# A graph kernel's attention blocks written out instead of looped, and its 125-row and 111-row transfers each cut in two

## The edit

The outer loop over attention's blocks is gone: each engine's program holds all 25 blocks one behind the other. The inner loops over edge tiles stay. Transfers with 125 rows (x, `scr_eye`, tables A and B, the output) are issued as one of 112 and one of 13 rows, those with 111 rows (edge lists) as one of 96 and one of 15, and the 125 rows of `stage`, which become 25 rows of `cnt`, as 80 to 16 and 45 to 9. Waits count twice as much where two transfers stand for one. In the table stage ScalarE's copy of the inverse counts moves from the middle of one turn of its list to the start of the next.

```diff
+LOAD_ROWS = ((0, 96), (96, REAL_ROWS))
+ROW_PARTS = ((0, 112), (112, BLK))
+ROWS_A = 16
@@ index_tables, sync
             for tile, lst in ((e_src, src), (e_dst, dst)):
-                sp.dma_start(tile[0:REAL_ROWS, :], lst[0:REAL_ROWS * EL].rearrange("(q n) -> q n", n=EL)).then_inc(edges_in, 16)
+                for a, z in LOAD_ROWS:
+                    sp.dma_start(tile[a:z, :], lst[a * EL:z * EL].rearrange("(q n) -> q n", n=EL)).then_inc(edges_in, 16)
...
-            sp.dma_start(T.x1[:, :, :], x.rearrange("(b n) f -> n b f", b=NBLK)).then_inc(loaded, 16)
+            for a, z in ROW_PARTS:
+                sp.dma_start(T.x1[a:z, :, :], x.rearrange("(b n) f -> n b f", b=NBLK)[a:z, :, :]).then_inc(loaded, 16)
...
-            sp.dma_start(scr_eye.rearrange("(k p) n -> p k n", p=BLK), eye[:, :, :]).then_inc(eye_out, 16)
+            for a, z in ROW_PARTS:
+                sp.dma_start(scr_eye.rearrange("(k p) n -> p k n", p=BLK)[a:z, :, :], eye[a:z, :, :]).then_inc(eye_out, 16)
@@ attention
         def blocks(eng, body):
-            body(0, -1)
-            with eng.Fori(0, TURNS_A, 1) as t:
-                t = bounded(t, 0, TURNS_A - 1)
-                for v in range(BPT):
-                    body(t, v)
+            for v in range(-1, TURNS_A * BPT):
+                body(0, v)
@@ attention, sync
-                    sp.dma_start(cnt[u * WIN:(u + 1) * WIN, (v + 1) % 2, :], stage[0:WM, w % 2, 0:SW]).then_inc(stage_out[w % 2], 16)
+                    sp.dma_start(cnt[u * WIN:u * WIN + ROWS_A, (v + 1) % 2, :], stage[0:ROWS_A * SBLK, w % 2, 0:SW]).then_inc(stage_out[w % 2], 16)
+                    sp.dma_start(cnt[u * WIN + ROWS_A:(u + 1) * WIN, (v + 1) % 2, :], stage[ROWS_A * SBLK:WM, w % 2, 0:SW]).then_inc(stage_out[w % 2], 16)
...
-                sp.dma_start(table_a[rows, :].rearrange("(b p) h -> p b h", p=BLK), a_st[:, g % NB, 0:len(blks), :]).then_inc(a_out[g % NB], 16)
+                for p0, p1 in ROW_PARTS:
+                    sp.dma_start(table_a[rows, :].rearrange("(b p) h -> p b h", p=BLK)[p0:p1, :, :], a_st[p0:p1, g % NB, 0:len(blks), :]).then_inc(a_out[g % NB], 16)
...
@@ attention, scalar: the loop over the tables
             for c in range(CH + 3):
+                if 2 <= c <= DCUTS + 1:
+                    a, z = some_nodes(c - 2)
+                    act.wait_ge(edges_summed, c - 1)
+                    act.activation(T.inv.rearrange("p (w m) -> p m w", m=WIN)[:, a:z, :],
+                                   psD[:, 0:(z - a) * NWIN].rearrange("p (m w) -> p m w", w=NWIN), ACT.Copy).then_inc(edges_read, 1)
...
-                if 1 <= c <= DCUTS:
-                    a, z = some_nodes(c - 1)
-                    act.wait_ge(edges_summed, c)
-                    act.activation(T.inv.rearrange("p (w m) -> p m w", m=WIN)[:, a:z, :],
-                                   psD[:, 0:(z - a) * NWIN].rearrange("p (m w) -> p m w", w=NWIN), ACT.Copy).then_inc(edges_read, 1)
```

More of the change, by code:

```diff
@@ L220, in _ @@
             sp.wait_ge(eye_ready, 1 + SBLK)
-            sp.dma_start(scr_eye.rearrange("(k p) n -> p k n", p=BLK), eye[:, :, :]).then_inc(eye_out, 16)
+            for a, z in ROW_PARTS:
+                sp.dma_start(scr_eye.rearrange("(k p) n -> p k n", p=BLK)[a:z, :, :], eye[a:z, :, :]).then_inc(eye_out, 16)
             sp.wait_ge(zpad_ready, 1)
             sp.dma_start(table_b[N:NPAD, :], zpad[:, :]).then_inc(zpad_out, 16)
-            sp.wait_ge(eye_out, 16)
+            sp.wait_ge(eye_out, 32)
             sp.wait_ge(dst16_out, 16)
@@ L231, in step @@
                 dve.wait_ge(step_done.sem, step_done.inc(ins))
-            dve.wait_ge(edges_in, 64)
+            dve.wait_ge(edges_in, 96)
             dve.tensor_copy(keys[:, 3, :], e_dst[:, :]).then_inc(keys_ready, 1)
@@ L310, in _ @@
                 last.then_inc(keys_turned, 1)
-            pe.wait_ge(loaded, 48)
+            pe.wait_ge(loaded, 64)
             pe.transpose(psT[0][:, 0:P], w_sb[:, :], T.ident[:, :]).then_inc(k_turned, 1)
@@ L514, in _ @@
             for s in range(2):
-                sp.sem_inc(stage_out[s], 16)
+                sp.sem_inc(stage_out[s], 32)
             def body(t, v):
@@ L534, in _ @@
                 sp.wait_ge(a_ready, g + 1)
-                sp.dma_start(table_a[rows, :].rearrange("(b p) h -> p b h", p=BLK), a_st[:, g % NB, 0:len(blks), :]).then_inc(a_out[g % NB], 16)
+                for p0, p1 in ROW_PARTS:
+                    sp.dma_start(table_a[rows, :].rearrange("(b p) h -> p b h", p=BLK)[p0:p1, :, :], a_st[p0:p1, g % NB, 0:len(blks), :]).then_inc(a_out[g % NB], 16)
                 sp.wait_ge(part_ready[2], g + 1)
-                sp.dma_start(table_b[rows, :].rearrange("(b p) h -> p b h", p=BLK),
-                             b_st[:, g % NB, 0:len(blks), :, :].rearrange("p b c h -> p b (c h)")).then_inc(b_out[g % NB], 16)
+                for p0, p1 in ROW_PARTS:
+                    sp.dma_start(table_b[rows, :].rearrange("(b p) h -> p b h", p=BLK)[p0:p1, :, :],
+                                 b_st[p0:p1, g % NB, 0:len(blks), :, :].rearrange("p b c h -> p b (c h)")).then_inc(b_out[g % NB], 16)
             for s in range(NB):
                 stores = (PAIRS - 1 - s) // NB + 1
-                sp.wait_ge(a_out[s], 16 * stores)
-                sp.wait_ge(b_out[s], 16 * stores)
+                sp.wait_ge(a_out[s], 32 * stores)
+                sp.wait_ge(b_out[s], 32 * stores)
         @block.gpsimd
@@ L706, in body @@
                     act.wait_ge(window_summed, t * (BPT * WPB) + w + 3)
-                    act.wait_ge(stage_out[w % 2], t * (BPT * WPB * 8) + 16 * (w // 2) + 16)
+                    act.wait_ge(stage_out[w % 2], t * (BPT * WPB * 16) + 32 * (w // 2) + 32)
                     act.activation(stage[0:WME, w % 2, :].rearrange("p (k n) -> p k n", k=2), psC[w % 2][0:WME, :, 0:HALF], ACT.Copy,
@@ L743, in _ @@
                     if g >= NB:
-                        act.wait_ge(b_out[s], 16 * (g // NB))
+                        act.wait_ge(b_out[s], 32 * (g // NB))
                     act.activation(b_st[:, s, 0:i, 0, :], psC[g % 2][0:BLK, 1, 0:i * H].rearrange("p (b h) -> p b h", h=H), ACT.Copy).then_inc(part_ready[0], 1)
@@ L777, in weigh @@
                         stored = ((v + 1) * WPB - 1 - s) // 2 + 1
-                        dve.wait_ge(stage_out[s], t * (BPT * WPB * 8) + 16 * stored + 16)
+                        dve.wait_ge(stage_out[s], t * (BPT * WPB * 16) + 32 * stored + 32)
                     dve.wait_ge(exp_ready, t * BPT + v + 1)
@@ L857, in tables @@
                 if g >= NB:
-                    dve.wait_ge(a_out[s], 16 * (g // NB))
+                    dve.wait_ge(a_out[s], 32 * (g // NB))
                 dve.tensor_tensor(a_st[:, s, 0:i, :], psC[g % 2][0:BLK, 0, 0:i * H].rearrange("p (b h) -> p b h", h=H),
@@ L913, in sync @@
             sp.wait_ge(self.rows_ready, c + 1)
-            sp.dma_start(rows[:, a // BLK:z // BLK, :], T.x1[:, a // BLK:z // BLK, :]).then_inc(self.out_done, 16)
-        sp.wait_ge(self.out_done, 16 * len(self.cuts))
+            for p0, p1 in ROW_PARTS:
+                sp.dma_start(rows[p0:p1, a // BLK:z // BLK, :], T.x1[p0:p1, a // BLK:z // BLK, :]).then_inc(self.out_done, 16)
+        sp.wait_ge(self.out_done, 32 * len(self.cuts))
     def tensor(self, pe):
```

## The program it belongs to

```python
h = x @ kernel
scores = leaky_relu(concat(h[src], h[dst]) @ kernel_attention, 0.2)
e = exp(clip(scores, -2.0, 2.0))
alpha = e / (segment_sum(e, src)[src] + 1e-7)
x = layernorm(x + segment_sum(h[dst] * alpha[:, None], src))

m = relu(concat(x[src], x[dst]) @ Wm1 + bm1)
m = relu(m @ Wm2 + bm2) @ Wm3 + bm3
agg = segment_sum(m, dst) / max(count(dst), 1)[:, None]
x = layernorm(x + x + relu(concat(x, agg) @ Wn1 + bn1) @ Wn2 + bn2)
```

## Baseline

| | before |
|---|---|
| median of 3 runs | 2083.1 us (2075.94 to 2091.39) |
| profiled execution, own time | 2084.37 us |
| its span in the trace | 2082.7 us |
| first stage and start of attention | 0 to about 75 us |
| attention's blocks | about 75 to 852 us |
| tables A and B | about 852 to 988 us |
| messages and update | about 988 to 2082 us |
| busy over the span: PE, DVE, ACT, POOL | 82%, 75%, 60%, 56% |

### Its profile

One profiled execution on the slowest core, in us unless ns is written; L12 is line 12 of the kernel. 1 busy time (PEld: TensorE's weight loads), 2 busy tenths in 40 slices (PEclk: granted clock), 3 DMA queues, 4 the chain that ended last, 5 costly groups with the idle time before them and its releaser, 6 DMA issues.

```text
span 2082.7 us, 54661 instructions
## 1 busy us (share of the span) xinstructions
PE 1702.8 (82%) x15435; PEld 1485.3 (71%) x15436; DVE 1570.0 (75%) x3407; ACT 1252.1 (60%) x2294; POOL 1166.0 (56%) x1204
## 2 busy tenths in 40 slices
PE   5466777767676666662899999999999999999986
PEld 3244666555565555541799999999999999999974
DVE  4577878776565556651788888888888888888886
ACT  3114666667777677332576666676667676767641
POOL 3212345545455545211777777777777777777730
PEclk9799988988878778785899999999999999999999
DMA  2112333434444434123544554455445444544421
GB/s 73 32 33 65 94 105 109 117 107 122 113 122 117 120 116 127 55 76 92 147 138 140 139 140 139 139 139 140 138 138 139 139 138 138 140 139 138 139 62 31
DMA packets 138295, 235.98 MB, mean 113 GB/s; under 512 B 24569, under 2 KB 89165, under 8 KB 138230
## 3 DMA queue, kind: packets, MB, share of 16 engines
q0 software_dynamic: 49632, 142.89, 24.5%
q1 hardware_dynamic: 88598, 92.44, 15.4%
HBM read 185.52 MB, written 10.66 MB: 94 GB/s over the span
## 4 chain that ended last, share of the span: by engine, by line
PE 51%; DVE 1%; issue 1%; ACT 0%; DMA 0%; POOL 0%; ACTq 0%; DVEq 0%; POOLq 0%
PE ps L1188 9%; PE ps L1189 9%; PE ps L1194 9%; PE ps L1172 8%; PE psA L1206 6%; PE ps L1180 4%; PE ps L1167 4%; PE ps L927 1%; PE ps L938 0%; PE ps L935 0%; PE psA L946 0%; DVE x L999 0%; DMA ga<-table_a,idx 0%; ACT u L960 0%; DVE stats L1010 0%
## 5 line engine op out<-in xcount | busy, mean ns | idle before, releaser
L1143 POOL DMA_INDIRECT ga<-table_a,idx x784 | 774.5, 988 | 244.9 <-issue 195.9
L1188 PE MATMUL ps<-wm_hi,h_hi 128*128 128x256 f32 x1568 | 420.8, 302 | 0.2 <-ACT h_hi L1239 0.2
L1243 ACT ACTIVATE h<-ps 128x512 bf16<-128x512 f32 x392 | 234.0, 597 | 282.7 <-PE ps L1194 282.7
L1189 PE MATMUL ps<-wm_lo,h_hi 128*128 128x256 f32 x1568 | 384.2, 279 | 0.0
L571 POOL DMA_INDIRECT head_n<-scr_eye,row_at x250 | 288.6, 1154 | 140.8 <-POOL row_at L567 99.1
L1332 DVE SCALAR_TENSOR_TENSOR rest<-ps,h 128x512 f32<-128x512 f32 x392 | 269.6, 688 | 120.1 <-ACT h L1243 117.5
L1188 PEld LDWEIGHTS ps<-wm_hi,h_hi 128*128 128x128 f32 x1568 | 294.4, 188 | 23.5 <-ACT h_hi L1239 1.2
L1189 PEld LDWEIGHTS ps<-wm_lo,h_hi 128*128 128x128 f32 x1568 | 295.5, 188 | 1.6
L623 PE MATMUL psC<-ring_n,ring_m 128*126 x1180 | 241.5, 338 | 54.5 <-DVE ring_n L803 34.0
L1326 DVE SCALAR_TENSOR_TENSOR h_lo<-ps,h_hi 128x512 fp32r<-128x512 f32 x392 | 264.3, 692 | 3.5 <-ACT h_hi L1239 3.5
L708 ACT ACTIVATE stage<-psC 126x626 f32<-126x626 f32 x125 | 86.1, 689 | 300.5 <-PE psC L632 292.7
(11 more groups left out here) (190 smaller groups left out, 2780.0 us busy)
## 6 DMA issues: line engine op xcount, KB each, us to landing
cnt<-stage SPq DMA_DIRECT2D x125, 305.2 KB
dstb<-scr_dst SPq DMA_DIRECT2D x196, 126.0 KB
ga<-table_a,idx POOLq DMA_INDIRECT x784, 2.9
bw<-table_b SPq DMA_DIRECT2D x196, 63.0 KB
table_b<-cnt SPq DMA_DIRECT2D x12, 375.0 KB
head_n<-scr_eye,row_at POOLq DMA_INDIRECT x250, 4.5
table_a<-pr SPq DMA_DIRECT2D x12, 250.0 KB
x<-in_x SPq DMA_DIRECT2D x1, 1562.5 KB
```

Source lines behind the costliest of these rows:

```text
L1143: pool.indirect_dma_start(ga[:, u, k, :], None, table_a, bass.IndirectOffsetOnAxis(ap=idx[:, u, k:k + 1], axis=0)).then_inc(gathered[u][k] ...
L1188: pe.matmul(ps2[q][:, t % 2, :], hi, w_hi[:, k, :], start=False, stop=True, skip_group_check=True)
L1189: pe.matmul(ps2[q][:, t % 2, :], hi, w_lo[:, k, :], start=False, stop=True, skip_group_check=True)
```

## On the chip

New time over old: 0.9547, so faster.

The kernel takes 1991.95 us (median of 4 runs) against 2087.24 us for the kernel before on the same chip: ratio 0.9547, 95% interval 0.9498 to 0.9595. The forecast was 2008 us.

The account below looks back on a forecast made before the run. In attention the prediction saw no engine full, each block bound by a chain of short waits between engines and transfers. Savings of 9 + 6 + 30 + 15 + 15 = 75 us gave 2008 us, range 1975 to 2050 (8 in 10).

Parts of the forecast that it names:

- the start: Ahead of the attention blocks: earlier first data for VectorE, 9 us, and a shorter wait before attention, 6 us.
- the counts: Attention blocks: shorter transfers return about half of VectorE's 63.3 us count waits and a little of TensorE's gather waits, 30 us.
- the table stage: Tables A and B: reordering and shorter stores return 15 us of ScalarE's 35.3 and 26.2 us waits; matmul chain stays.
- The loop: Attention blocks: straight code saves about 15 us of VectorE's long "issue" idles at the loop's edges, near 24 us together.
- The strongest way to the slow side: Written-out code runs cold, each of 24 blocks stalls some 5 us: 120 us, about 2128 us; slower by over 1%: 0.04.
- the edge lists: At the start: if narrow 111-row transfers cause most of VectorE's wait for first data until 16.3 us, cutting gives some 9 us.
- the store of the unit rows: Before attention opens: the 7.9 us wait, taken to be behind this store, gives back 6 us.

## Looking back

### Why the forecast of 2008 us held the result, and which of its steps were off

The forecast was 75 us faster with a range of 1975 to 2050 us; measured were 1991.95 us, 95 us faster than the kernel before on the same chip. The direction and the range held, but the sum was made of terms that missed on both sides. That it came within 20 us owes something to luck: the start and the counts were priced 14 us too high, the table stage some 30 us too low.

**The main cause of the measured outcome is the table stage, where shorter stores and a later copy of the inverse counts work together.** The stage, between the attention blocks and the messages, went from 130.9 to 85.4 us in the traces, half of the 90.1 us by which the span shrank. ScalarE makes that copy, and it went from the middle of one turn of its list to the start of the next. With the stores of tables A and B cut in two parts and the copy moved, and nothing else, the kernel took 2037.21 us, ratio 0.9757, about 51 us less, and the stage 87.4 us. The cut stores alone gave a ratio of 0.9851 (stage 103.1 us), the moved copy alone 0.9997 (131.7 us).

**The step that failed: "reordering and shorter stores should return 15, since the chain through the matmuls stays".** The stage gave 45.5 us, three times that. ScalarE waited 35.3 us there on the sums of inverse counts and 26.2 us on table B's stores, and the forecast took a quarter of the two. But ScalarE makes the transposed x that TensorE's next products wait for, so its waits were themselves in the chain: TensorE's weight loads had waited 35.1 us for that copy, and after the change they waited 9.7 us. The forecast also had no term for the stage's end, where all engines wait for the last table store to land: ScalarE idled there 15.28 us before and 5.56 after, about 10 of the 45.5 us. Every kernel with cut table stores has this wait at 5.3 to 5.6 us, every one with whole stores at 14.0 to 15.3.

The granted clock of the stage also rose, from 0.72 to 0.83, and the same 241 matmuls took 52.0 us instead of 62.3. That can't be the main part: these are 10.3 us at most. Where the clock of this stage fell to 0.63, in the kernel with only the counts' store cut, the matmuls took 11.6 us more and the stage 5.6 us more. By that pair of traces, an estimate for the clock's part of the 45.5 us is some 5 us.

**The loop: 15 us forecast, 16 us timed** (ratio 0.9925, 2070.57 us, with the blocks written out alone), and 21.5 us of the blocks in its trace. The reason held as well. From one block's product with the counts to the next is a step; the five steps across a jump back shortened by 19.3 us together and the nineteen others by 2.1. With three turns of eight blocks the two steps that kept a jump stayed at 31.6 and 29.5 us, against 25.5 and 25.3 with none. The strongest way to the slow side, that written-out code stalls some 5 us in every block, is refuted: VectorE's idle times on "issue" ahead of its one-hot rows sank from 59.3 to 7.0 us. Why a jump costs that much can't be seen in these traces.

**The counts' store: 30 us forecast, 24 us timed, between 15 and 32** (2065.32 us, ratio 0.9887, with that store cut alone). The size was near, the account of it not borne out. VectorE's wait for the counts fell by 6.2 us of 63.3, not by half, and in the full change it even grew to 75.9 us. The gain itself is real, in the trace 13.4 us of the blocks, nearly all in the steps without a jump, but the waits don't say by which path it comes. That the one-hot gathers land sooner is possible and not shown: the median was 5.4 us with the blocks written out and the store whole, 4.3 with all stores cut as well, and 3.7 to 4.9 us in kernels whose blocks were left alone. The mean share of the 16 DMA engines rose in the blocks from 0.37 to 0.57 with that store cut alone, at nearly the same rate, 107 and 109 GB/s. The Trainium skill, "DMA: Bandwidth & Descriptors", section "Why a DMA increments its semaphore by 16 and not by 1", lets a transfer use the largest number of engines up to 16 that divides the slowest dimension of both sides. By that rule, an estimate, 125 rows to 25 go over 5 engines and 80 to 16 over 16; the higher share fits this, but no row of these traces counts the engines of a transfer.

**The start: 15 us forecast, 7 us seen.** The forecast took 9 us for the edge lists and 6 for the store of the unit rows. The edge lists did arrive 8.2 us earlier (16.32 to 8.16 us), but the second cast then ran beside GpSimd's iota of 5.67 us and took 5.70 us instead of 1.12. VectorE's wait at the barrier before attention went from 7.90 to 4.32 us; that the store of the unit rows is what it waits for was the forecast's assumption, and no kernel changed that store alone. The forecast counted the earlier arrival in full and didn't ask what VectorE would run beside from then on. The Trainium skill, "SBUF — State Buffer", section "Who interferes with whom", says that a cast and a GpSimd instruction can block each other for the whole instruction. By that rule, the trace agrees: the cast ends 0.5 us after the iota.

The parts nearly add up. The three savings timed in separate kernels, 0.75% for the loop, 1.13% for the counts and 2.43% for the tables, make 4.31%, the whole change has 4.53%. The rest, 0.22% or some 5 us, is near the 7 us of the start, which no kernel isolated; the intervals of the ratios are wider than that difference.

### What to carry to other kernels

Two waits in a row on one engine hide each other: with the copy moved alone ScalarE's wait for the sums fell from 35.3 to 0.9 us and the time stayed, since its next wait, for table B's stores, rose from 26.2 to 56.4 us; both had to go. Before such a pair is priced, follow what the waiting engine makes for the next one, not its idle time alone, and look at what the end of the stage waits for: here about 10 us. Cutting a transfer of 125 rows into a large part and a small rest is worth trying: it gave 24 us on the counts' stores and 31 us on the tables'. An input that arrives earlier should be checked for what its work will then run beside.

### What was not expected of the hardware

- The cut of the counts' store keeps the DMA engines busier for the same bytes, also with transfers that weren't cut. With that cut alone, between 130 and 800 us the sync engine's queue went from 17.3% of the 16 engines' time for 35.20 MB to 28.4% for 36.13 MB, and the queue of the gathers, left as they were, from 19.6% for 35.86 MB to 28.6% for 36.76 MB. Per byte that is about 1.6 and 1.4 times as much time. The kernel was faster all the same. The cut of the tables' stores alone left the sync queue's share of the whole span as it was, 15.4% before and 15.5%.
- With the stores cut, the long issues on the sync engine were gone: in the table stage one issue of table A's store took up to 3.49 us before, and up to 0.86 us for a part after. Why the long ones were long the traces don't show.
- What a loop's jump back costs can be read closely only at the first one: 32.6 us for that step in all four kernels with six turns and the blocks' transfers as before, 27.6 with the blocks written out. At the four others a step varies by up to 3.3 us between kernels with the same blocks, so their savings of 4.9, 2.8, 2.2 and 4.4 us don't show that one jump costs more than another.
